# A two-layer transformer on one core: rounded copies and negative parts on ScalarE, keys' eviction on VectorE, Pool behind the normed rows, merges in turn

## What was changed

- The rounded copy of queries and of keys (48 of 128x512) goes from VectorE to ScalarE.
- In the wide stage min(a, 0) (32 of 128x512, out of PSUM) goes from VectorE to ScalarE, as Relu(-a), and Exp then takes it with scale -1.
- The eviction of the keys with their bias is one tensor_tensor of 128x512 on VectorE in place of four activations of 128x128 on ScalarE.
- Pool's additions and zero fills of a visit wait for the visit's normed row; in the first attention stage the zero fill of `nm` is done once at the start.
- The first three tiles of x are loaded ahead of w1, the other five behind it. The merges become steps of VectorE's side stream, their products lie in banks 5 to 7, and TensorE waits for the single merge that a projection needs. Pool's masks become steps of its side stream.
- All four ORDER strings are new.

```diff
 "pool": / "dve": / "act": / "pe":   (all four strings of ORDER replaced)
...
+            sp.dma_start(loaded["x"][:, 0:early], ins["x"][:, 0:early]).then_inc(load["x"], 16)
+            sp.dma_start(loaded["w1"][:], ins["w1"]).then_inc(load["w1"], 16)
+            sp.dma_start(loaded["x"][:, early:], ins["x"][:, early:]).then_inc(load["x_late"], 16)
...
         def pool_attention(e, s, t):
+            pool_rstd(e, s)
             if s["first"]:
                 e.wait_ge(s["load"], 16)
-            pool_rstd(e, s)
+            yield
+            e.wait_ge(*at(s, "xn_ready"))
             e.tensor_tensor(s["xb"], X[:, t, :], s["w"]["bo"], ALU.add).then_inc(up(s, "xb_ready"), 1)
-            if s["kind"] == "soft":
+            if s["kind"] == "cross":
                 e.memset(s["nm"], 0.0).then_inc(up(s, "nm_zero"), 1)
             yield

         def pool_wide(e, s, t):
             pool_rstd(e, s)
+            yield
+            e.wait_ge(*at(s, "xn_ready"))
             e.memset(s["kv"], 0.0).then_inc(up(s, "kv_zero"), 1)
...
         def split(e, s, a):
-            e.tensor_copy(s["hi"][:, a:a + NG, :].bitcast(F32R), s["qk"][:, a:a + NG, :]).then_inc(up(s, "hi_ready"), 1)
-            yield
             e.wait_ge(*at(s, "hi_ready", 1 + a // NG))
             e.scalar_tensor_tensor(s["qks"][:, a:a + NG, :], s["hi"][:, a:a + NG, :], const["k_lo"] if a else const["q_lo"],
                                    s["qk"][:, a:a + NG, :], ALU.mult, ALU.add).then_inc(up(s, "split_ready"), 1)
...
         def dve_attention(e, s, t):
+            e.wait_ge(*at(s, "k_out"))
+            e.tensor_tensor(s["qk"][:, NG:2 * NG, :], PS[:, b0, :].rearrange("p (g q) -> p g q", g=NG),
+                            s["w"]["bqk"][:, NG:2 * NG].unsqueeze(2).to_broadcast([128, NG, T]), ALU.add).then_inc(up(s, "k_ready"), 1)
...
         def dve_wide(e, s, t):
-                e.tensor_scalar(s["ex4"][:, u % 2], PS[:, unit_bank(s, u), :], 0.0, None, ALU.min).then_inc(up(s, "low_ready"), 1)
...
         @block.vector
             def prepare(e):
+                e.wait_ge(load["w1"], 16)
+                e.wait_ge(lora_product, 1)
+                for a in range(2):
+                    e.scalar_tensor_tensor(w["wqk"][:, 512 * a:512 * a + 512], PS[:, 6 + a, :], LORA_SCALE,
+                                           w["wqk"][:, 512 * a:512 * a + 512], ALU.mult, ALU.add).then_inc(lora_merged, 1)
+                    yield
...
+        def act_hi(e, s, a):
+            e.activation(s["hi"][:, a:a + NG, :].bitcast(F32R), s["qk"][:, a:a + NG, :], ACT.Copy).then_inc(up(s, "hi_ready"), 1)
...
         def act_attention(e, s, t):
-            for out_key, ready, a, bank in (("q_out", "q_ready", 0, b1), ("k_out", "k_ready", NG, b0)):
-                e.wait_ge(*at(s, out_key))
-                for g in range(NG):
-                    last = e.activation(s["qk"][:, a + g, :], PS[:, bank, g * T:(g + 1) * T], ACT.Identity,
-                                        bias=s["w"]["bqk"][:, a + g:a + g + 1])
-                last.then_inc(up(s, ready), 1)
-                yield
+            e.wait_ge(*at(s, "q_out"))
+            for g in range(NG):
+                last = e.activation(s["qk"][:, g, :], PS[:, b1, g * T:(g + 1) * T], ACT.Identity,
+                                    bias=s["w"]["bqk"][:, g:g + 1])
+            last.then_inc(up(s, "q_ready"), 1)
+            yield
+            if soft:
+                for a, ready in ((0, "q_ready"), (NG, "k_ready")):
+                    e.wait_ge(*at(s, ready))
+                    act_hi(e, s, a)
+                    yield
...
         def act_wide(e, s, t):
             for u in range(4):
                 ex = s["ex4"][:, u % 2]
+                e.wait_ge(*at(s, "u_out", u + 1))
+                if u >= 2:
+                    e.wait_ge(*at(s, "feat_ready", u - 1))
+                e.activation(ex, PS[:, unit_bank(s, u), :], ACT.Relu, scale=-1.0).then_inc(up(s, "low_ready"), 1)
+                yield
                 e.wait_ge(*at(s, "low_ready", u + 1))
-                e.activation(ex, ex, ACT.Exp).then_inc(up(s, "ex_ready"), 1)
+                e.activation(ex, ex, ACT.Exp, scale=-1.0).then_inc(up(s, "ex_ready"), 1)
                 yield
...
         def pe_attention(e, s, t):
+            merged = s["first"] and s["stage"] is SOFT
+            if merged:
+                e.wait_ge(lora_merged, 4 if b1 == 5 else 1)
...
+            if merged:
+                e.wait_ge(lora_merged, 2)
...
             e.wait_ge(*at(s, "q_ready"))
+            if merged:
+                e.wait_ge(lora_merged, 4)
+                e.wait_ge(masks_ready, 1 + 2 * NG)
...
         @block.tensor
-            e.wait_ge(masks_ready, 1 + 2 * NG)
-            e.wait_ge(zeros_ready, ZEROS)
-            e.wait_ge(lora_merged, 4)
```

More of the change, by code:

```diff
@@ L58 @@
[L58 to L62, removed]
@@ new lines @@
+        "1030122220300023222321032212032200030302031320110330012220332100331111110331103013011012313100330013"
+        "3000031110031330000111013322233111103333302313132303331321131200133023333333030002002030220110222220"
+        "2022003220221111302222310110110313031232112210303022011312222310203001330300300313300002002000303020"
+        "1231223100010331111303030301200100100133202132311333333131333333333323303013231313213112110110110220"
+        "2002020112123133222220202332012230300322032020300310031010000301120011322310012301023222332023000030"
@@ L66 @@
+        "3000032033131220101122210002111032213230303233030313213333332312310123010203002201222201000220322020"
+        "2101010101200021112211311010202023200001110201220032100120232221211020311110001012223333223211123110"
+        "33133133330333333333333332313333333333"
     ),
     "act": (
-        "2201201012222002001101121012202122021000101211220202120100102222211120000023222011221130133003301330"
-        "2303333231313113113033302333303313003031333133333300310010102302202200002211112221220132032313310213"
@@ L70 @@
[L70 to L73, removed]
+        "2212211010002222211002110012020221222001000001212121110022220110010022222112100310002202111122202103"
+        "3333003100233303323133313233101133130133333033313033013003333313001001102122220222223201101210020021"
@@ L74 @@
+        "0221202101321331132313122303330300300030030302312302302303030023331332303303233130330130031131131111"
+        "1110011200021321222202222122022120010031031003200330302303030103330332323032032333031130330033313132"
+        "1320330220020120120112112021212102121001021202200000112001222010203331333230023331103300023322332131"
+        "13313003030033332203322332112110121133303333333331333333233"
     ),
     "pe": (
-        "2202210100211200212102102010210212010121202120110012222220202200101021201221001201200210122023101202"
@@ L77 @@
[L77 to L81, removed]
@@ L82 @@
-        "013023332331321201212010221121213333333333333333333233313333"
+        "2221210121200120120210201202120102120221001020021012211202202002010202120211012101200120120230210211"
+        "2012010210212201010103013320323213233132332032331031132031303303203303133103133013013300130331303031"
+        "3100101101202210201223122010010221221220210201022012011032133232302333103232103010321303023033002130"
+        "3302300323031033201320330030233213103301300311330101101110120110230212012021221212201021202010131302"
@@ L83 @@
+        "3203032203100332300330230330322301301302003132310330230033132033010323303210202101220011220101212032"
+        "1012201211012022000010220122013030323321301332130032203032113301230031032320233101313301323030320323"
+        "130332031323302121212101211201132133333333333333333033333333"
     ),
@@ L108 @@
     "o_out": {"soft": ("o_out",), "linear": ("o_out",), "wide": ("o_out",) * 3 + ("f_out",)},
-    "qk_ready": {"soft": ("q_ready", "k_ready"), "linear": ("q_ready", "k_ready")},
+    "q_ready": {"soft": ("q_ready",), "linear": ("q_ready",)},
+    "k_ready": {"soft": ("k_ready",), "linear": ("k_ready",)},
     "p_ready": {"soft": ("p_ready",) * NI, "linear": ("p_ready",) * NI},
@@ L116 @@
     "split_ready": {"soft": ("split_ready",) * 2, "linear": ("split_ready",) * 2},
-    "low_ready": {"linear": ("qlow_ready",) + ("low_ready",) * 2, "wide": ("low_ready",) * 4 + ("gz_ready",) * 2},
+    "low_ready": {"linear": ("qlow_ready",) + ("low_ready",) * 2, "wide": ("low_ready",) * 4},
+    "gz_ready": {"wide": ("gz_ready",) * 2},
     "feat_ready": {"linear": ("feat_ready",) * 2 + ("qrow_ready",), "wide": ("feat_ready",) * 4},
@@ L129 @@
 }
-for name in ("stat_ready", "mv_ready", "ve_ready", "rs_ready", "xn_ready", "xT_out", "xT_ready"):
+for name in ("stat_ready", "mv_ready", "xn_ready", "xT_out", "xT_ready"):
     SHARED[name] = {kind: (name,) for kind in ("soft", "linear", "wide", "gate")}
+SHARED["side_ready"] = {"soft": ("ve_ready", "rs_ready", "xb_ready"), "linear": ("ve_ready", "rs_ready", "xb_ready"),
+                        "cross": ("ve_ready", "rs_ready", "xb_ready", "nm_zero"),
```

(112 more changed lines are left out.)

24 lines of the change are left out of this document (8 added, 16 removed).

## The computation

```python
x = x + L0_attn(ln(x))    # causal softmax attention, 16 heads of 8; weights W + 0.5 * (la.T @ lb.T) merged
x = x + L0_xattn(ln(x), ctx, ctx)  # linear attention: q, k through elu + 1, out = cumulative sum / cumsum(q)
x = x + L0_ffn(ln(x))     # 8 experts of 256, the best 2 per row, silu(g) * u
x = x + L1_attn(ln(x))    # "wide": 16 heads of 64, linear attention, sigmoid gate
#   q = elu(x @ Wq) + 1; k = elu(x @ Wk) + 1; g = sigmoid(x @ Wg + bg)
#   kv = k.T @ v; out = (q * SCALE) @ kv / clip(q . sum(k), 1e-6) * g; out @ Wo
x = x + L1_xattn(ln(x), ctx, ctx, mask)   # softmax attention with a mask, 16 heads of 8
x = x + L1_ffn(ln(x))     # 8 experts of 512, the best 1 per row, relu
```

## Baseline

| | before |
|---|---|
| median of 3 executions | 584.91 us (578.64 to 586.20) |
| profiled execution: its time, its span | 585.97 us, 584.0 us |
| granted TensorE clock, mean | 0.875 |
| busy: TensorE (matmul) | 486.2 us, 83% |
| busy: VectorE | 369.6 us, 63% |
| busy: ScalarE | 234.0 us, 40% |
| busy: Pool | 126.2 us, 22% |
| chain of waits, by engine | TensorE 50%, VectorE 21%, DMA 10%, Pool 7%, issue 6%, ScalarE 4% |
| chain, by line | VectorE's normed rows (L563) 2%, VectorE's split (L571) 3% |

### Its profile

How to read it: one execution, slowest core, us unless ns; L and a number is a source line. 1 busy time by engine, 2 the same in 40 slices (tenths; PEclk the granted TensorE clock), 3 DMA queues, 4 the chain that set the end, 5 groups by cost and what they waited for, 6 DMA issues and landing times.

```text
span 584.0 us, 10963 instructions
## 1 busy us (share of the span) xinstructions
PE 486.2 (83%) x3976; PEld 382.6 (66%) x4004; DVE 369.6 (63%) x1114; ACT 234.0 (40%) x678; POOL 126.2 (22%) x236
## 2 busy tenths in 40 slices
PE   3898678897998869879999799999789999984582
PEld 1766656665886747577697468886564898762572
DVE  2851795667686646959767788767388845726220
ACT  1414622335442342535544455553336355450131
POOL 5100111242011061321002431020343020054201
PEclk9957856678887996989999899999889999995897
DMA  8930000023133210232231032321101534312661
GB/s 286 355 127 1 2 1 1 1 69 100 38 96 121 68 38 4 71 99 90 79 103 55 28 105 81 97 93 35 29 1 31 161 118 123 123 51 64 207 204 46
DMA packets 36229, 49.70 MB, mean 85 GB/s; under 512 B 3504, under 2 KB 26800, under 8 KB 36048
## 3 DMA queue, kind: packets, MB, share of 16 engines
q1 hardware_dynamic: 34384, 45.33, 24.6%
q0 software_dynamic: 1792, 3.67, 2.1%
HBM read 39.16 MB, written 9.83 MB: 84 GB/s over the span
## 4 chain that ended last, share of the span: by engine, by line
PE 50%; DVE 21%; DMA 10%; POOL 7%; issue 6%; ACT 4%; SPq 1%; POOLq 0%; DVEq 0%; ACTq 0%
PE PS L1271 5%; PE PS L1390 4%; PE PS L1141 4%; PE PS L1145 3%; PE PS L1167 3%; PE PS L1323 3%; PE PS L1387 3%; DVE lane_qks L571 3%; PE PS L1307 2%; POOL y_in L516 2%; PE PS L1211 2%; DMA y_in<-f_ys,f_slot 2%; PE PS L1162 2%; DVE lane_xn L563 2%; PE PS L1279 2%
## 5 line engine op out<-in xcount | busy, mean ns | idle before, releaser
L465 POOL TENSOR_TENSOR lane_ve<-lane_mv,lane_eps 128x1 f32<-128x1 f32 x48 | 11.2, 233 | 328.8 <-DVE lane_mv L559 328.7
L980 ACT ACTIVATE lane_qk<-PS,in_w 128x128 f32<-128x128 f32 x192 | 54.3, 377 | 31.3 <-PE PS L1141 24.7
L596 DVE TENSOR_REDUCE lane_mx<-PS 128x4 f32<-128x512 f32 x64 | 42.0, 684 | 16.0 <-PE PS L1167 15.8
L987 ACT ACTIVATE lane_p<-PS 128x512 f32<-128x512 f32 x64 | 35.4, 597 | 36.2 <-PE PS L1186 36.0
L1390 PE MATMUL PS<-in_w,lane_xT 128*128 128x512 f32 x96 | 46.8, 606 | 3.0 <-DVE lane_p L875 2.7
L1271 PE MATMUL PS<-xbT,w_ring 128*128 128x128 f32 x296 | 44.1, 296 | 1.2 <-ACT xbT L1011 0.8
L1271 PEld LDWEIGHTS PS<-xbT,w_ring 128*128 128x128 f32 x296 | 39.3, 206 | 3.8 <-issue 3.1
L516 POOL DMA_INDIRECT y_in<-f_ys,f_slot x24 | 23.1, 960 | 76.9 <-DMA f_ys<-y_out_sb 71.2
L571 DVE SCALAR_TENSOR_TENSOR lane_qks<-lane_hi_v,in_consts,lane_qk 128x512 fp32r<-128x512 f32 x48 | 35.7, 743 | 0.6
L968 ACT ACTIVATE lane_xT<-PS 128x128 f32<-128x128 f32 x48 | 13.3, 280 | 54.5 <-PE PS L1125 54.4
L1211 PE MATMUL PS<-lane_p,lane_v 128*32 128x128 f32 x768 | 33.6, 330 | 1.8 <-ACT lane_p L987 1.4
(11 more groups left out here) (195 smaller groups left out, 1145.0 us busy)
## 6 DMA issues: line engine op xcount, KB each, us to landing
w_ring<-in_w_dram SPq DMA_DIRECT2D x37, 384.0 KB, 3.0
w_ring<-in_w_dram SPq DMA_DIRECT2D x18, 514.0 KB, 3.6
f_ys<-y_out_sb SPq DMA_DIRECT2D x59, 64.0 KB, 1.5
in_w<-in_w_dram SPq DMA_DIRECT2D x1, 3072.0 KB, 13.7
lane_p<-in_w_dram SPq DMA_DIRECT2D x4, 514.0 KB, 5.4
f_xs<-xb_in SPq DMA_DIRECT2D x2, 832.0 KB, 8.7
xb_in<-f_xs SPq DMA_DIRECT2D x5, 320.0 KB, 6.0
in_w<-in_w_dram SPq DMA_DIRECT2D x2, 772.0 KB, 10.9
```

Source lines behind the costliest of these rows:

```text
L596: e.tensor_reduce(s["mx"][:, i, :], PS[:, (b1, b0)[i % 2], :].rearrange("p (g k) -> p g k", g=NG), AX.X, ALU.max).then_inc(up(s, "max_read ...
L980: last = e.activation(s["qk"][:, a + g, :], PS[:, bank, g * T:(g + 1) * T], ACT.Identity, bias=s["w"]["bqk"][:, a + g:a + g + 1])
L987: e.activation(s["p"][:, i].rearrange("p g q -> p (g q)"), PS[:, (b1, b0)[i % 2], :], ACT.Exp, scale=float(HD) ** -0.5).then_inc(up(s, "p_ ...
```

## Expected

TensorE was taken as the bound between the kernel's ends, VectorE close behind. 585 - 4 (start) - 6 (normed rows) - 8 (VectorE's load) + 2 (ScalarE) = 569, with some 2 us more from the clock: 567 us, range 554 to 580.

## Measured

Faster: a run takes 4.9% less time than it did.

| | before | after |
|---|---|---|
| median | 585.56 us (4 executions) | 560.18 us (554.36 to 568.75, 4 executions) |
| ratio | | 0.9509, 95% interval 0.9441 to 0.9576: faster by 4.9% |
| profiled execution: its time, span | 585.97, 584.0 us | 555.66, 553.7 us |
| granted clock, mean | 0.875 | 0.909 |
| TensorE busy / idle | 486.2 / 97.8 us | 466.3 / 87.4 us |

The span is 30.3 us shorter. TensorE's busy time gives 19.9 us of that for the same matmuls, its idle time 10.4 us.

What follows compares the result with a forecast made beforehand.

Steps and rivals of the forecast that it cites:

- The reason given for the middle of the kernel: Between the ends: TensorE bounds, VectorE close behind; VectorE's lighter load saves some 8 us, shorter normed rows 6 us.
- TensorE bounds the kernel between its ends: From 60 to 209 and 240 to 390 us: TensorE busy 79 to 97 per cent, VectorE 67 to 79.
- VectorE loses 26 us by the moves: VectorE holds 21 per cent of the chain; 26 of its 370 busy us gone saves some 8 us there.
- ScalarE gains 21 us: Copies and negative parts added, keys' evictions removed; at ScalarE's 4 per cent of the chain this costs 2 us.
- The first projection at about 10.4 us: At the start: projection waits for one merge of about 0.65 us and starts near 10.4, not 14.74; 4 us less.
- The normed rows fall from 713 to 347 ns: VectorE's 32 normed rows should halve with Pool's work behind them: 12 us of VectorE, 6 on the chain.
- The clock adds some 2 us: Clock, 0.66 at 60 to 110 us where TensorE had most gaps, should give some 2 us more saving.

## Afterwards

### Why the prediction was right, and where its reasoning was not

The prediction was 567 us, faster by over 2%; measured were 560.18 against 585.56 us, 4.9% faster. The direction and the size hold. The reason given for the middle of the kernel does not.

**The main cause is that the work was redivided and the engines' orders were made anew for that division; neither alone gives anything: 595.0 us with the new division alone and 595.6 with the new orders and start alone, 560.2 with both, against some 586 before.** The four corners:

| | old orders | new orders and start |
|---|---|---|
| old division | 586 us | 595.6 us |
| new division (copies, negative parts, keys) | 595.0 us | 560.2 us (with Pool's wait) |

The corner at the lower left has as many instructions on VectorE and ScalarE as the changed kernel (1058 and 662) and nearly its busy times (351.0 and 252.5 us against 346.7 and 253.7) and is 35 us slower than it. Pool's wait and the start, which that corner also lacks, cost 3 to 6 and 4 to 7 us when undone singly, too little for the 35. In the old orders VectorE reaches its split (the combination of a rounded copy with the full value) where its own copy had ended and waits 11.9 us for ScalarE's, and 13.6 us for the wide stage's Exp; in the changed kernel these waits are 0.4 and 5.8 us. So what VectorE no longer does doesn't reach TensorE: its matmuls wait 59.9 us for VectorE there, about as long as in the kernel before (57.4), against 43.1 in the changed kernel. Of the 43.4 us between the two profiled spans (597.1 and 553.7), 10.5 lie in TensorE's idle time and 32.9 in its busy time, at a mean clock of 0.861 against 0.909. With the old division in the new orders it is the other way about: TensorE comes to work that VectorE hasn't made, and waits 65.4 us for it, 12.0 of them for splits (2.4 in the changed kernel, 4.1 before).

Each moved operation stands where the other engine had begun it, in orders made for another division. That the old orders could be mended with less than new strings is not excluded, and what new strings made for the old division would give was not measured. So it is shown that the two need each other as they stand, not how much of the gain needs the redivision.

Step by step:

- *TensorE bounds the kernel between its ends, VectorE close behind.* It held: TensorE is 84% busy after, and of its waits most end on VectorE, 57.4 us before and 43.1 after. When 48 copies and 32 negative parts went back to VectorE alone, they rose to 64.8 us and the time from 560 to 598.5.
- *VectorE loses 26 us by the moves and 12 by shorter normed rows; 26 us less load gives 7% of its share of the chain, 8 us.* The load was forecast well in durations of its groups (431.7 us in sum before, 395.5 after: 36 less; the busy time, which counts overlapping instructions once, fell by 23). The step from load to time failed. With the two moves alone in the old orders VectorE was 31 us less busy and the kernel took 599.4 us, a ratio of 1.0296 to the kernel before. A share of a chain times a share of load did not forecast the time here, where in-order engines hand work to each other: what counted was whether the handed-over result was there when the receiver came to it.
- *ScalarE gains 21 us, at a price of 2.* Its busy time rose by 19.7 us, as forecast. The price is not a share of its chain either: with the two moves alone in the old orders VectorE waited 21.7 us for ScalarE's copies and 13.9 for its Exp, with the new ones 0.4 and 5.8. What the load alone costs with the new orders was not measured by itself.
- *The first projection at about 10.4 us, 4 us saved, after one merge.* It started at 12.06, 2.7 us saved. The low-rank product ended at 10.1 instead of 9.3 us, because its operands landed at 5.49 instead of 4.67 us; that landing varies (5.3 us in a run with the old start, 5.0 in one with the new, where the first projection started at 11.53), so this part is chance. The term that was missed is the merges: the lane that goes first has its queries' bank among those of the low-rank product, so it waits for all four, 1.54 us in place of the 0.65 of one. With the start put back alone the kernel took 564.2 us, 4 to 7 more.
- *The normed rows fall from 713 to 347 ns, 12 us of VectorE, 6 on the chain.* The cause was right: with Pool put back beside them they took 739 ns. They fell only to 471 ns, 7.8 us, because Pool's work for one lane still meets rows of another: of the 32 rows, the 24 that meet no addition or zero fill take 0.33 to 0.41 us, and the eight that meet one take 0.47 to 2.42 and end within 0.1 us of the end of a Pool instruction. When Pool was put back the kernel took 3 us more by the medians and 6 by the ratios, within the spread, so the 6 on the chain are neither shown nor excluded. The Trainium skill, SBUF — State Buffer, "SBUF: two separate sides", states that VectorE and GpSimd share a port pair, and that of a GpSimd instruction and a VectorE instruction in a two-port mode the one that starts first has it for its whole length while the other blocks. The traces agree with that rule: 739 ns with Pool beside the rows, 347 in the gate stages without, and the common ends.
- *The clock adds some 2 us.* Much too small. TensorE's busy time fell by 19.9 us for the same matmuls, with the mean clock going from 0.875 to 0.909. Executions of one and the same kernel show what clock is worth: the changed kernel spans 552.4 us at a mean clock of 0.912 and 566.6 at 0.882; the kernel before 575.6 at 0.894 and 585.9 at 0.865. That is 3.6 to 4.7 us for each 0.01, so the 0.034 between the two profiles stands for an estimated 12 to 16 of their 30 us. At the same clock, 0.893 and 0.894, the two kernels span 562.6 and 575.6 us: 13 us are left that are not the clock's. Nor is the clock all that sets the corners apart: at 0.882 the changed kernel spans 566.6 us and the old division in the new orders 589.1. The clock is no cause from outside, for it goes with the kernel: on one and the same chip the new orders ran at 0.862 to 0.882 with the copies and negative parts on VectorE and at 0.879 to 0.910 with them on ScalarE (eight executions each). TensorE's idle time shrank from 97.8 to 87.4 us, and every variant slower than the kernel before has at least as much of it as that kernel, at clocks that don't follow it: 107.0 us at 0.880 (old division in new orders), 104.7 at 0.865 (copies and negative parts back alone), 97.9 at 0.861 (new division in old orders). So the sum of idle time does not fix the clock by itself, and which gaps do was not tested. The Trainium skill, TensorE: Matmul & The Clock Gate, "Part 1: The HAM clock gate", states that activity releases the throttle and that there are two levels, 1.2 and 2.4 GHz. The traces show both levels (0.50 and 1.00) and that an unchanged program lands on different means; they don't show what decides it.

That the forecast came out near is partly luck. It gave 18 us, 16 to the work and the start and 2 to the clock, and 25 were measured. By the estimate above, 13 of them are the work's and the start's, and the clock's part was put far too low. The 14 us that it gave to VectorE's load and the normed rows were argued from shares of the chain, a step that had the wrong sign in the old orders, where the moves cost 14 us. That the new orders fit the new division was assumed, not worked out.

### What to carry to other kernels

Where engines run a fixed interleaving, cost a move of work together with the place of its result in the receiver's order: the same moves (copies and negative parts) were a loss of 14 us in orders made for the old division, and undoing them cost 38 us in orders made for the new. Read from the bottleneck's own waits whether a lighter engine helps it: TensorE's waits for VectorE went from 57.4 to 43.1 us in the changed kernel, and to 60 when VectorE was made lighter in the old orders. Test each half alone before the gain is put down to either. When a forecast for a kernel bound by TensorE is summed, price the clock from executions of one kernel at different mean clocks; here 0.01 of mean clock was 3.6 to 4.7 us.

### What the runs showed of the hardware

- The granted clock varies from execution to execution of an unchanged program (0.865 to 0.894 for the kernel before on one chip, 0.882 to 0.912 for the changed one) and the span with it (10 and 14 us).
- A normed row on VectorE (128x128, 0.35 us) that meets an addition or a zero fill of Pool ends within 0.1 us of the end of a Pool instruction: 2.42 us beside a zero fill of 2.02 us.
- A 128x512 rounded copy from SBUF takes 420 ns on VectorE and 630 ns on ScalarE; four 128x128 evictions with bias take 1.14 us on ScalarE where one of 128x512 takes 0.68 us on VectorE. The Trainium skill, Perfetto Trace Analysis, "Optimizing Scalar/DVE Operations", says that VectorE is faster where a performance mode is available, that moving some work to ScalarE may still make sense when VectorE is saturated, and that larger operations can improve the throughput of a saturated engine. The two pairs of durations agree with it; here VectorE was 63% busy, and the move paid only with orders made for it.
- The zero fill of the experts' rows and the load of the wide stage's weights end at 34 us in the kernel before and run from 58 to 84 us in the changed one, as Pool's fill comes later. The old division in the new orders has them later still, from some 70 us on, and its clock is 0.56 at 30 to 40 us all the same, with a DMA share of 0.00: the transfers don't lower the clock there.
